# Interleaving the high and low parts of the weights of a matmul in one tile

## The edit

Each parity's high and low parts become the even and odd words of one tile of 128 x 1024 x 2 words. Between the two tiles lie 68 words (272 bytes) per partition that nobody uses. `hi[par]` and `lo[par]` are now views with a step of two words; ScalarE and VectorE write through them, VectorE reads one, and TensorE loads its weights through them. No instruction is added or taken away.

```diff
-        hi = sb("hi", [P, 2, T], f32r)
-        lo = sb("lo", [P, 2, T], f32r)
+        pair_0 = sb("pair_0", [P, T, 2], f32r)
+        gap = sb("gap", [P, 68])
+        pair_1 = sb("pair_1", [P, T, 2], f32r)
+        hi = [pair_0[:, :, 0], pair_1[:, :, 0]]
+        lo = [pair_0[:, :, 1], pair_1[:, :, 1]]
...
-                nc.scalar.activation(hi[:, par, :], hw[:, par, :], ACT.Copy).then_inc(hi_done, 1)
+                nc.scalar.activation(hi[par], hw[:, par, :], ACT.Copy).then_inc(hi_done, 1)
...
-                return nc.tensor.matmul(big_ps[:, par, o:o + HALF], part[:, par, k * P:(k + 1) * P],
+                return nc.tensor.matmul(big_ps[:, par, o:o + HALF], part[par][:, k * P:(k + 1) * P],
                                         signT[:, k, o:o + HALF], start=(k == 0 and part is hi),
                                         stop=(k == K - 1 and part is lo))
...
-                nc.vector.tensor_tensor(lo[:, par, :], hw[:, par, :], hi[:, par, :].bitcast(f32),
+                nc.vector.tensor_tensor(lo[par], hw[:, par, :], hi[par].bitcast(f32),
                                         ALU.subtract).then_inc(lo_done, 1)
```

## What the kernel has to compute

```python
w = weights[subjects]; b = bias[subjects]
h = jnp.einsum('bct,bcd->bdt', x, w) + b[:, :, None]       # 128x128 by 128x1024
mean = jnp.mean(h, axis=-1, keepdims=True)
var = jnp.mean(jnp.square(h - mean), axis=-1, keepdims=True)
xn = (h - mean) * jax.lax.rsqrt(var + 1e-5) * ln_weight + ln_bias
out = jnp.einsum('bsk,ok->bso', xn, jnp.sign(weight))       # 128x1024 by 1024x1024
out = out * jnp.max(jnp.abs(weight)) * gamma + beta
return x + out
```

## The kernel as it stood

| | before |
|---|---|
| median of two runs | 1215.55 us |
| profiled execution, its own time | 1214.16 us |
| its span | 1212.3 us |
| TensorE matmul (PE) busy | 1194.9 us, 99% |
| TensorE weight load (PEld) busy | 1025.6 us, 85% |
| VectorE (DVE) busy | 997.3 us, 82% |
| ScalarE (ACT) busy | 902.2 us, 74% |
| GpSimd (POOL) busy | 186.6 us, 15% |
| large product in the chain that ended last | 76% |
| projection in that chain | 18% |

### Profiler output for the unedited kernel

How to read it: one execution, slowest core, us unless ns; L and a number is a source line. 1 busy time by engine, 2 the same in 40 slices (tenths; PEclk the granted TensorE clock), 3 DMA queues, 4 the chain that set the end, 5 groups by cost and what they waited for, 6 DMA issues and landing times.

```text
span 1212.3 us, 20908 instructions
## 1 busy us (share of the span) xinstructions
PE 1194.9 (99%) x6368; PEld 1025.6 (85%) x6369; DVE 997.3 (82%) x1311; ACT 902.2 (74%) x1802; POOL 186.6 (15%) x136
## 2 busy tenths in 40 slices
PE   6999999999999999999999999999999999999998
PEld 5888888888888888888888888888888888888887
DVE  7888888888888888888888888887888888888886
ACT  6677777777777777777777777777777777777773
POOL 0111111111111111111111111111111111111111
PEclk9999999999999999999999999999999999999999
DMA  7223322332332332233233223323323322332331
GB/s 278 70 105 112 130 104 104 132 110 104 120 122 104 108 134 104 104 127 115 104 117 125 104 104 134 108 104 123 119 104 113 129 104 104 132 110 104 121 122 69
DMA packets 41723, 140.65 MB, mean 116 GB/s; under 512 B 6385, under 2 KB 7410, under 8 KB 41714
## 3 DMA queue, kind: packets, MB, share of 16 engines
q1 hardware_dynamic: 39632, 140.53, 32.4%
q10 hardware_dynamic: 2082, 0.01, 0.1%
HBM read 73.41 MB, written 67.11 MB: 116 GB/s over the span
## 4 chain that ended last, share of the span: by engine, by line
PE 95%; DVE 2%; ACT 1%; issue 1%; DMA 1%; POOL 0%; SPq 0%; DVEq 0%; ACTq 0%
PE big_ps L308 76%; PE h_ps L278 18%; DMA w_rows<-in_L_ffn_weight 1%; DVE signT L433 0%; DVE h L387 0%; PE var_ps L288 0%; ACT hw L230 0%; DVE lo L403 0%; DVE sq_turn L409 0%; ACT hi L222 0%; DVE xs L395 0%; ACT w_sign L243 0%; DVE scaled L498 0%; DVE ys L376 0%; PE big_ps L330 0%
## 5 line engine op out<-in xcount | busy, mean ns | idle before, releaser
L308 PE MATMUL big_ps<-signT,hi 128*128 128x512 f32 x2064 | 651.8, 396 | 2.1 <-DVE signT L433 2.1
L308 PE MATMUL big_ps<-signT,lo 128*128 128x512 f32 x2064 | 638.9, 390 | 0.0
L308 PEld LDWEIGHTS big_ps<-signT,lo 128*128 128x128 f32 x2064 | 387.7, 188 | 84.1
L308 PEld LDWEIGHTS big_ps<-signT,hi 128*128 128x128 f32 x2064 | 378.3, 188 | 74.5 <-DVE signT L433 2.3
L230 ACT ACTIVATE hw<-h,lnw_t 128x128 f32<-128x128 f32 x1024 | 314.2, 390 | 135.6 <-DVE h L387 135.6
L572 POOL TENSOR_TENSOR rstd<-var_eps,neg_half 128x1 f32<-128x1 f32 x128 | 185.5, 1449 | 983.4 <-DVE var_own L425 976.6
L403 DVE TENSOR_TENSOR lo<-hw,hi 128x1024 fp32r<-128x1024 f32 x129 | 158.0, 1225 | 151.3 <-ACT hi L222 151.3
L278 PEld LDWEIGHTS h_ps<-subj_w,xc 128*128 128x128 f32 x2048 | 249.3, 192 | 9.9
L278 PE MATMUL h_ps<-subj_w,xc 128*128 x2048 | 249.9, 275 | 0.0
L207 ACT ACTIVATE x_copy<-xs 128x1024 f32<-128x1024 f32 x128 | 135.3, 1057 | 140.4 <-DMA xs<-in_x 140.4
L387 DVE TENSOR_TENSOR h<-h_ps,bias_dev 128x1024 f32<-128x1024 f32 x128 | 156.5, 1222 | 30.0 <-PE h_ps L278 30.0
(11 more groups left out here) (33 smaller groups left out, 136.3 us busy)
## 6 DMA issues: line engine op xcount, KB each, us to landing
xs<-in_x SPq DMA_DIRECT2D x128, 512.0 KB, 3.7
out<-ys SPq DMA_DIRECT2D x127, 512.0 KB, 2.9
w_rows<-in_L_ffn_weight SPq DMA_DIRECT2D x8, 512.0 KB, 8.0
subj_w<-in_L_cond_weights SPq DMA_DIRECT2D x1, 512.0 KB, 12.7
bias_dev<-in_fside_8xS SPq DMA_DIRECT2D x1, 512.0 KB, 13.5
out_gain<-in_L_ffn_gamma SPq DMA_DIRECT2D x1, 512.0 KB, 8.8
out_shift<-in_L_ffn_beta SPq DMA_DIRECT2D x1, 512.0 KB, 9.6
out<-ys SPq DMA_DIRECT2D x2, 256.0 KB, 2.0
```

What stands on the lines that cost most here:

```text
L308: return nc.tensor.matmul(big_ps[:, par, o:o + HALF], part[:, par, k * P:(k + 1) * P], signT[:, k, o:o + HALF], start=(k == 0 and part is hi),
```

## Expected

TensorE was taken to bound the kernel. Of at most 62 us (15 ns x 4,128 matmuls), a little over half, 35 us, would come off 1215.6, giving 1180 us, range 1158 to 1232.

## Timing with the edit

Run time went up by 1.5%.

| | before | after |
|---|---|---|
| median of two runs | 1215.55 us | 1233.34 us (1232.32 and 1234.37) |
| profiled execution, its own time | 1214.16 us | 1234.37 us |
| its span | 1212.3 us | 1231.8 us |
| PE busy | 1194.9 us | 1213.3 us |
| PEld busy | 1025.6 us | 1053.0 us |

The kernel became slower: after over before is 1.0146, with a 95% interval of 1.0103 to 1.019, or 17.8 us on the medians.

A forecast was written before the change was run, and what follows sets the result against it.

The forecast's parts named there:

- TensorE bounds the kernel: Where the change acts, TensorE is busy 8.42 of 8.42 us of one image; large-product matmuls start 228 ns apart.
- The strided writes stay hidden: High part (1.06 us) and low part (1.22 us) write every second word; even half a microsecond more on each stays hidden.
- Some 15 ns of each matmul are not the stream: Large product: 228 ns per matmul against 213 estimated for 512 columns; upper bound of the gain 62 us.
- a regular collision of the weight reads with it: Weight loads and sign stream, both stepping one word from equal offsets, collide 35 cycles per matmul; removing over half gains 35 us.
- For one parity the change alters the distance of the weights from the signs: Large product: besides the read step, one parity's weights change distance from the signs; no separate size was given.
- The strongest way to the other side: Weight reads touch twice as many memory stretches: 15 ns become 30, about 1275 us; a smaller 5 ns gives 1236.
- the 0.32 for no change of over 2%: Whole kernel: chance 0.32 that the time stays within 2%, beside 0.50 faster and 0.18 slower by over 2%.

## Looking back

### Why the prediction was wrong

The prediction was 1180 us, in a range of 1158 to 1232, with an even chance of a gain over 2%. The kernel took 1233.34 us, 1.46% slower. The main cause of the outcome is the step of two words in TensorE's weight reads: put alone into the kernel before, with tiles, places and writers untouched, it took 1236.23 us against 1215.46, 20.8 us more, or 5.0 ns for each of the 4,128 matmuls. The distance between the starts of two matmuls, once it had settled within a product (the steady distance below), rose from 226.7 to 233.3 ns. The 68 unused words give 3 us of that back: without them the changed kernel took 1236.45 us.

Point by point:

- **TensorE bounds the kernel, and the distance between its matmuls is the term that counts.** Right. All of the 17.8 us lie in the large product, 7.38 us an image before, 7.54 and 7.50 by parity after; TensorE stays busy without a break.
- **The strided writes stay hidden.** Right. ScalarE's pass went from 1061 to 1140 ns and VectorE's stayed at about 1226, and in the changed kernel with adjacent weight reads the parity that kept its place was back at 7.38 us, strided writes and all.
- **Some 15 ns of each matmul are not the stream, and they are a regular collision of the weight reads with it, of which a little over half will go: 35 us.** This step failed, in its reason and in its sign: the excess over the stream rose, from 13 to 20 ns in the steady stretch. It was there (226.7 ns against 213, an estimate for 512 columns if each takes one cycle at 2.4 GHz); the 228 ns that were taken for a strict rhythm are an average that includes some of the first nine distances, which vary between 224 and 236 ns. That the excess was a cost of the words that a load reads was never shown by the profile, and it does not hold: with weight loads of 32 columns in place of 128 the steady distance was 231.7 ns, and the kernel took 1218.19 us. What a change of step does to it was guessed from the picture of two readers that pass each other, with no row behind it. In no arrangement tried did the steady distance fall below 226.7 ns, so none was better than the kernel before.
- **For one parity the change alters the distance of the weights from the signs.** Moving that parity does act, though whether through the distance or through the tile's own address was not separated. With adjacent reads and writes, one parity moved by 256 bytes kept its 226.7 ns, while the other, moved by 272 bytes, went to 233.3 ns, and that kernel took 1225.32 us against 1215.95. With reads at a step of two, the 272 bytes saved 1.2 ns, from 233.3 to 232.1.
- **The strongest way to the other side: a double step touches twice as many stretches of memory, and 5 ns of that give 1236 us.** This is where the time came out: 5.0 ns a matmul and 1236.23 us with the step alone. That the 5 ns came true is luck, as they were not worked out from any row. The measured order of the steps (one, two, four words: 226.7, 233.3, 236.6 ns) fits a cost that grows with the stretches that a load touches, though not in proportion, and at four words the weight loads, recorded at 315 ns, have no idle time left and may bound the kernel themselves. The loads of 32 columns speak against a plain sum over stretches. 1236 us is 1.7% above the time before, so this case fell under the 0.32 for no change of over 2%, and yet outside the range, which ended at 1232: the range left out a case that the prediction itself had priced.

The Trainium skill, in SBUF — State Buffer, section "Door 1: The DMA port swizzle (why `[64,N]` ≈ `[32,N]`)", has a note that the memory is read in lines of 16 bytes and that full speed needs at least two consecutive accesses to each line. By these two accesses, a step of two float32 words would still be free and a step of four would not. The load's own recorded length nearly agrees (188, 194 and 315 ns at steps one, two and four). The matmuls beside it do not: the step of two, two accesses to a line, already cost 5.0 ns in each. For such a chain the length of the load is the wrong thing to look at: the same 188 ns stood beside distances of 227 and of 233 ns.

The Trainium skill, in TensorE: Matmul & The Clock Gate, section "Back-to-back issue gap", gives about 216 ns as the isolated distance for 512 columns at the full clock and about 131 ns in a sustained stream of loads and matmuls, in which, it says, both set the spacing. No steady distance here was below 226.7 ns, and the measurement decides; that both set the spacing fits, since the address pattern of the load moved it.

What stays open is the mechanism below that. The loads' place alone, with equal instructions and equal recorded lengths, moves the spacing by 6.6 ns, and four words of it are enough. That suggests that TensorE's two read streams interact; the spacings settle or cycle as if each matmul's delay shifted the next load against the stream. No run shows the interaction itself. Why the excess does not shrink with the load is open, and how much of the 13 ns that remain at best another place would remove was not tried.

### What to carry to other kernels

Where TensorE runs matmul after matmul with a new weight load for each, try adjacent weight reads first (a step of two words cost 1.7% here), and treat the place of the loaded tile, and with it its distance from the streamed one, as a parameter: four words were worth 6.6 ns of 227 here, without any change of instruction. Read such effects from the distance between starts, by parity or by buffer, and not from the recorded length of a matmul or of a load. When a gain rests on an excess over an ideal figure, measure first what that excess reacts to; one kernel with a smaller load would have shown that this one did not react as supposed.

### What the runs showed of the hardware that had not been expected

- A weight load that ends well before the next matmul starts (188 and 194 ns of 227 and 233) still moves the spacing of the matmuls: 226.7 ns with adjacent reads, 233.3 at a step of two words. At a step of four it was 236.6, beside loads of 315 ns.
- The effect of a tile's place depends on the step: 272 bytes made the steady distance 6.6 ns longer with adjacent reads and 1.2 ns shorter with a step of two.
- Spacings form patterns that repeat from image to image: settled at 227 or 233 ns, in turn 232 and 235, or in a cycle of eleven between 227 and 237.
- A load of 128 columns is recorded 188 ns long and one of 32 columns 109 ns, yet in the steady stretch the matmuls with the smaller load came 5 ns further apart. The smaller load helped only at the start of a product: its first distance was 232 ns against 315.
- ScalarE's pass slowed by 79 ns when it wrote every second word of float32r (1061 to 1140 ns; 1127 with TensorE's reads adjacent again); VectorE's, at 1225 to 1227 ns, did not.
